# A ring of twelve mask pieces, another order of TensorE's work at both ends, and half of a weight split moved to ScalarE

## The diff under test

The ring has twelve pieces in place of ten. To make room, only pairs 14 and 15 keep x1 in a buffer of their own, and x1 of fourteen pairs goes to DRAM (twelve before); pair 1 joins the pairs that are stored late, and the late stores are issued at other steps. At the start TensorE multiplies pair 0 with its conditioning matrices before it spreads the row of constants, and 14 warming matmuls go. The high part of W2 is rounded half by GpSimd and half by ScalarE (all by GpSimd before), and VectorE takes two more sign pieces in pair 0 and adds the bias of pairs 0 and 1 later. At the end of the first stage the second half of the last difference is summed after the first. In the second stage pair 0 is quantized in quarters, the first of them by VectorE alone, and the last pair is multiplied and stored in parts of 512, 256 and 256 columns.

```diff
-R = 10
+R = 12
...
-ODD_STORED = tuple(range(1, LAST, 2))
-EVEN_STORED = (6, 8)
-LATE_STORED = (0, 2, 4)
-LATE_BODY = {14: 0, 12: 1, 10: 2}
-ON_CHIP = (10, 12, 14)
+ODD_STORED = tuple(range(3, LAST, 2))
+EVEN_STORED = (6, 8, 10, 12)
+LATE_STORED = (0, 1, 2, 4)
+LATE_AT = {(10, 0): 3, (12, 0): 2, (14, 0): 1, (14, 8): 0}
+ON_CHIP = (14,)
...
-DVE_FIRST = (1, 13, 15)
+DVE_FIRST = (1, 3, 5, 13, 15)
...
+LAST_PARTS = (slice(0, HALF), slice(HALF, HALF + QT), slice(HALF + QT, L))
...
+        def last_part(j):
+            return (ab[:, 0, :], ab[:, 1, 0:QT], dif[0][:, 0, 0:QT])[j]
...
+            load_mask(5)
...
-            for i in range(2):
-                cols = slice(i * HALF, (i + 1) * HALF)
-                sp.wait_ge(last_res, i + 1)
+            for j, cols in enumerate(LAST_PARTS):
+                sp.wait_ge(last_res, j + 1)
                 sp.dma_start(out_rows[LAST][:, cols], x1_of(LAST)[:, cols]).then_inc(stored[3], 16)
             for i in range(4):
-                sp.wait_ge(stored[i], 16 * (PAIRS // 4 + (i == 3)))
...
-                for i in range(2):
+                for i in range(1 if t >= CHUNKS - KC else 2):
                     mm = pe.matmul(dif[par][:, i, :], lhs, ring[:, t % R, i * HALF:(i + 1) * HALF],
                                    start=(c == 0), stop=(c == KC - 1))
                 mm.then_inc(sign_used, 1)
+                if t == CHUNKS - 1:
+                    last_difference()
+
+            def last_difference():
+
+                for c in range(KC):
+                    lhs = xs[LAST % 2][:, c, 2:4, :].rearrange("p a r -> p (a r)")
+                    mm = pe.matmul(dif[1][:, 1, :], lhs, ring[:, (CHUNKS - KC + c) % R, HALF:L],
+                                   start=(c == 0), stop=(c == KC - 1))
+                mm.then_inc(last_sum, 1)
...
+            cond_y(0)
             spread_row()
-            keep_warm(6, dif[0][:, 0, :], warm[:])
-            cond_y(0)
-            keep_warm(8, dif[0][:, 0, :], warm[:])
             pe.wait_ge(table_in, 16)
...
-            keep_warm(2, dif[0][:, 0, :], bf16_row)
             pe.wait_ge(rows_sb, 2)
-            for half, there in enumerate([last_dif0_sb, last_dif1_sb]):
-                pe.wait_ge(there, 1)
...
-                        pe.wait_ge(q_sb if k >= KC // 2 else first_q, 1)
+                        if k % 2 == 0:
+                            pe.wait_ge(first_q, k // 2 + 1)
                         for i in range(2):
                             mm = pe.matmul(dst[:, i, :], q8[:, b, k, :], w_bf(k)[:, i * HALF:(i + 1) * HALF],
                                            start=(k == 0), stop=(k == KC - 1))
...
-                pe.wait_ge(q_sb, pair + 1)
+                pe.wait_ge(q_sb, pair)
                 wait(pe, acc_sb, pair - 3)
+                if pair == LAST:
+                    for j, cols in enumerate(LAST_PARTS):
+                        if j == 2:
+                            pe.wait_ge(acc_sb, 13)
+                        for k in range(KC):
+                            mm = pe.matmul(last_part(j), q8[:, b, k, :], w_bf(k)[:, cols], start=(k == 0), stop=(k == KC - 1))
+                        mm.then_inc(last_mm, 1)
+                    continue
                 for i in range(2):
                     for k in range(KC):
                         mm = pe.matmul(dst[:, i, :], q8[:, b, k, :], w_bf(k)[:, i * HALF:(i + 1) * HALF],
                                        start=(k == 0), stop=(k == KC - 1))
-                    if pair == LAST:
-                        mm.then_inc(last_mm, 1)
-                if pair < LAST:
-                    mm.then_inc(mm_done, 1)
+                mm.then_inc(mm_done, 1)
...
+            def weights_high(k):
+                act.wait_ge(w_in[k], 16)
+                nc.scalar.activation(w_hi[:, k, :], w_raw[:, k, :], ACT.Copy).then_inc(w_hi_act, 1)
...
-                    wait(act, odd_stored, 16 * (pair // 2))
+                    wait(act, odd_stored, 16 * (pair // 2 - 1))
...
+                    if s == 0 and p == 1:
+                        weights_high(7)
...
-                    if s == 7 and p in LATE_BODY:
-                        store_late(LATE_BODY[p])
+                    if (p, s) in LATE_AT:
+                        store_late(LATE_AT[p, s])
+                    if p == 0 and s in (9, 12, 15):
+                        weights_high({9: 4, 12: 5, 15: 6}[s])
                     if p > 0 or s + LEAD >= SIGNS_AHEAD:
...
             def round_h2(pair):
-                wait(act, q_sb, pair - 1)
                 src = h2t[:, pair].rearrange("p k r -> p (k r)")
-                parts = [(slice(0, HALF), first_rnd), (slice(HALF, L), rnd_sb)] if pair == 0 else [(slice(0, L), rnd_sb)]
-                for cols, done in parts:
-                    nc.scalar.activation(rnd[:, pair % 2, cols], src[:, cols], ACT.Identity, bias=magic[:, 0:1],
-                                         scale=inv_scale[:, 0:1]).then_inc(done, 1)
+                if pair == 0:
+                    for j in range(1, 4):
+                        cols = slice(j * QT, (j + 1) * QT)
+                        nc.scalar.activation(rnd[:, 0, cols], src[:, cols], ACT.Identity, bias=magic[:, 0:1],
+                                             scale=inv_scale[:, 0:1]).then_inc(first_rnd, 1)
+                    return
+                if pair == 2:
+                    act.wait_ge(first_q, 4)
+                wait(act, q_sb, pair - 2)
+                nc.scalar.activation(rnd[:, pair % 2, :], src, ACT.Identity, bias=magic[:, 0:1],
+                                     scale=inv_scale[:, 0:1]).then_inc(rnd_sb, 1)
...
-            for i in range(2):
-                act.wait_ge(last_mm, i + 1)
-                nc.scalar.activation(acc[:, 1, i * HALF:(i + 1) * HALF], prod[LAST % 4][:, i, :], ACT.Copy)\
+            for j, cols in enumerate(LAST_PARTS):
+                act.wait_ge(last_mm, j + 1)
+                nc.scalar.activation(acc[:, 1, cols], last_part(j), ACT.Copy)\
...
-                dve.wait_ge(w_hi_sb, k + 1)
+                dve.wait_ge(*high_done(k))
...
                 for s in range(STEPS):
-                    if p == 0 and s == 13:
+                    if p == 1 and s == 5:
                         add_bias(0)
+                    if p == 1 and s == 6:
+                        add_bias(1)
+                    if p == 1 and s == 0:
+                        weights_low(7)
...
-                    if p == 0 and s in (1, 2, 4, 6, 8, 11, 14):
-                        weights_low({1: 0, 2: 1, 4: 2, 6: 3, 8: 4, 11: 5, 14: 6}[s])
-                    if p == 1 and s == 0:
-                        weights_low(7)
+                    if p == 0 and s in (0, 1, 3, 5, 10, 13, 15):
+                        weights_low({0: 0, 1: 1, 3: 2, 5: 3, 10: 4, 13: 5, 15: 6}[s])
...
+            dve.wait_ge(last_sum, 1)
+            nc.vector.tensor_copy(last_dif[:, HALF:L], dif[1][:, 1, :]).then_inc(last_dif_dve, 1)
             dve.wait_ge(ht_sb, 2 * LAST + 2)
             abs_max_of(h2t[:, LAST, :, 0:C], LAST)
-
-            dve.wait_ge(sign_used, CHUNKS)
-            nc.vector.tensor_copy(last_dif[:, HALF:L], dif[1][:, 1, :]).then_inc(last_dif1_sb, 1)
...
             def quantize(pair):
                 b = pair % 2
                 wait(dve, mm_done, pair - 1)
                 if pair == 0:
-                    for half, (there, low, done) in enumerate([(first_rnd, first_low, first_q), (rnd_sb, low_sb, q_sb)]):
-                        part = rnd[:, 0, half * HALF:(half + 1) * HALF]
-                        dve.wait_ge(there, 1)
+                    src = h2t[:, 0].rearrange("p k r -> p (k r)")
+                    for j in range(4):
+                        cols = slice(j * QT, (j + 1) * QT)
+                        part = rnd[:, 0, cols]
+                        if j == 0:
+                            nc.vector.tensor_scalar(part, src[:, cols], inv_scale[:, 0:1], MAGIC, ALU.mult, ALU.add)\
+                                .then_inc(own_rnd, 1)
+                            dve.wait_ge(own_rnd, 1)
+                        else:
+                            dve.wait_ge(first_rnd, j)
                         nc.vector.tensor_scalar(part, part, MAGIC + 127.0, MAGIC - 127.0, ALU.min, ALU.max)\
-                            .then_inc(low, 1)
-                        dve.wait_ge(low, 1)
-                        nc.vector.tensor_scalar(q8[:, 0, 4 * half:4 * half + 4].rearrange("p k r -> p (k r)"), part,
-                                                MAGIC, None, ALU.subtract).then_inc(done, 1)
+                            .then_inc(first_low, 1)
+                        dve.wait_ge(first_low, j + 1)
+                        nc.vector.tensor_scalar(q8[:, 0, 2 * j:2 * j + 2].rearrange("p k r -> p (k r)"), part,
+                                                MAGIC, None, ALU.subtract).then_inc(first_q, 1)
+                    nc.vector.tensor_tensor(both[:], xsc[:], const[:, B:B + 1], ALU.mult).then_inc(sc_sb, 1)
```

(66 more changed lines are left out.)

## The program it belongs to

```python
def reference(x, itok, coeff, mask, Wc, W2, b2, w_int, w_scale, bias):
    y = jnp.einsum('bct,bcd->bdt', x, Wc[itok])           # a 64x64 matrix for each batch
    x = x + attn(y)      # FFT autocorrelation, top-6 lags, softmax, weighted shifted sums
    h2 = jnp.einsum('bsi,oi->bso', x, W2) + b2
    h2 = h2 + jnp.einsum('bsi,bio->bso', x, 2 * mask - 1) * coeff[:, None, None]
    scale = abs(h2).max() / 127                           # one maximum over all batches
    q = clip(round(h2 / scale), -127, 127)
    return x + bf16(q @ w_int.T) * bf16(scale * w_scale) + bias
```

## Baseline

| what | value |
|---|---|
| time, median of 3 runs (lowest to highest) | 468.47 us (466.66 to 469.21) |
| the profiled execution: its own time / its span | 466.03 us / 464.2 us |
| busy: TensorE / VectorE / ScalarE | 448.7 / 311.7 / 308.5 us |
| mean DMA rate over the span | 367 GB/s |
| moved by DMA | 170.20 MB |
| chain that ended last, by engine | TensorE 75%, DMA 12%, issue 7%, VectorE 3% |
| the same, DMA of mask pieces alone | 7% |
| DMA share and rate, 22 to 45 us | 1.02, 416 GB/s |
| DMA share and rate, 68.5 to 92 us | 0.96, 385 GB/s |
| DMA share and rate, 115.5 to 139 us | 1.00, 400 GB/s |
| 1 MB load of mask, from issue to landing (median) | 8.9 us |
| load of x1 back from DRAM, from issue to landing (median) | 9.8 us |

### Its profile

One profiled execution on the slowest core, in us unless ns is written; L12 is line 12 of the kernel. 1 busy time (PEld: TensorE's weight loads), 2 busy tenths in 40 slices (PEclk: granted clock), 3 DMA queues, 4 the chain that ended last, 5 costly groups with the idle time before them and its releaser, 6 DMA issues.

```text
span 464.2 us, 5929 instructions
## 1 busy us (share of the span) xinstructions
PE 448.7 (97%) x2081; PEld 318.8 (69%) x2088; DVE 311.7 (67%) x464; ACT 308.5 (66%) x382; POOL 15.7 (3%) x19
## 2 busy tenths in 40 slices
PE   8998799999999999999999999999999999899996
PEld 3465587878787878787777777877787888544442
DVE  0568566767676757575757666756767585778885
ACT  2676476767676777767676857786676656755652
POOL 0326000000000000000000000000000000000000
PEclk9999899999999999999999999999999999999999
DMA  8999999999999999999999999999999996963434
GB/s 289 417 416 413 387 401 364 408 383 419 390 409 380 421 411 417 402 419 393 420 414 418 371 411 413 417 388 402 375 419 405 376 364 261 361 274 137 180 137 182
DMA packets 30973, 170.20 MB, mean 367 GB/s; under 512 B 5715, under 2 KB 5843, under 8 KB 14548
## 3 DMA queue, kind: packets, MB, share of 16 engines
q1 hardware_dynamic: 26530, 154.66, 82.8%
q10 hardware_dynamic: 4402, 15.07, 8.6%
HBM read 155.03 MB, written 14.68 MB: 366 GB/s over the span
## 4 chain that ended last, share of the span: by engine, by line
PE 75%; DMA 12%; issue 7%; DVE 3%; POOL 1%; ACT 1%; POOLq 0%; SPq 0%; DVEq 0%
PE dif L428 20%; PE lin L445 9%; PE lin L446 9%; PE lin L447 9%; DMA ring_i<-in_mask 7%; PE ab L363 5%; PE dif L566 5%; PE lin L566 3%; PE ab L566 3%; DMA w_raw<-in_w2t 3%; PE ab L408 2%; PE ab L401 2%; PE dif L354 2%; DMA x_scratch<-x_late 2%; PE dif L558 1%
## 5 line engine op out<-in xcount | busy, mean ns | idle before, releaser
L616 ACT ACTIVATE ring<-ring_i 128x1024 fp32r<-128x1024 int32 x163 | 165.1, 1052 | 45.3 <-DMA ring_i<-in_mask 44.5
L428 PE MATMUL dif<-ring,xs 128*128 128x512 f32 x512 | 173.5, 422 | 2.1 <-DVE ring L890 1.8
L428 PEld LDWEIGHTS dif<-ring,xs 128*128 128x128 f32 x512 | 89.6, 190 | 27.8 <-issue 7.1
L445 PE MATMUL lin<-w_hi,xw 128*128 128x512 f32 x240 | 94.5, 394 | 3.6 <-DVE w_lo L932 3.6
L446 PE MATMUL lin<-w_lo,xw 128*128 128x512 f32 x240 | 94.5, 394 | 0.0
L447 PE MATMUL lin<-w_hi,xs 128*128 128x512 f32 x240 | 94.2, 392 | 0.0
L890 DVE TENSOR_SCALAR ring<-ring_i 128x1024 fp32r<-128x1024 int32 x93 | 63.9, 694 | 11.3 <-DMA ring_i<-in_mask 10.8
L445 PEld LDWEIGHTS lin<-w_hi,xw 128*128 128x128 f32 x240 | 45.4, 189 | 14.4 <-issue 4.4
L446 PEld LDWEIGHTS lin<-w_lo,xw 128*128 128x128 f32 x240 | 45.2, 188 | 10.2
L447 PEld LDWEIGHTS lin<-w_hi,xs 128*128 128x128 f32 x240 | 45.2, 188 | 10.2
L897 DVE SCALAR_TENSOR_TENSOR h2t<-dif,const,h2t 64x1024 f32<-64x1024 f32 x31 | 39.7, 1279 | 2.1 <-ACT h2t L624 1.3
(11 more groups left out here) (136 smaller groups left out, 477.3 us busy)
## 6 DMA issues: line engine op xcount, KB each, us to landing
ring_i<-in_mask SPq DMA_DIRECT2D x128, 1024.0 KB, 8.9
back<-x_scratch SPq DMA_DIRECT2D x12, 512.0 KB, 9.8
out<-back SPq DMA_DIRECT2D x12, 512.0 KB, 2.6
x_odd<-in_x ACTq DMA_DIRECT2D x8, 512.0 KB, 7.9
w_raw<-in_w2t SPq DMA_DIRECT2D x8, 512.0 KB, 10.2
x_scratch<-x_odd ACTq DMA_DIRECT2D x7, 512.0 KB, 7.6
x_keep<-in_x ACTq DMA_DIRECT2D x5, 512.0 KB, 7.8
x_late<-in_x ACTq DMA_DIRECT2D x3, 512.0 KB, 8.2
```

The source lines that it names most:

```text
L428: mm = pe.matmul(dif[par][:, i, :], lhs, ring[:, t % R, i * HALF:(i + 1) * HALF], start=(c == 0), stop=(c == KC - 1))
L445: pe.matmul(lin[:, i, :], xw[:, k, :], w_hi[:, k, cols], start=(k == 0), stop=False)
L616: nc.scalar.activation(ring[:, t % R, :], ring_i[:, t % R, :], ACT.Copy, scale=2.0, bias=-1.0)\
```

## A guess before measuring

The prediction took TensorE's matmuls to bound the sixteen pairs, with DMA close behind. Start 4, loop 2, second stage 2.5 and last parts 0.5 sum to 9 us of 468.5, so about 459.5 us; range 455.5 to 465.5.

## On the chip

The kernel needs nearly the same time, 0.43% less.

The changed kernel takes 465.24 us (median of 19 runs, 463.76 to 467.66), the kernel before 467.62 us in the same comparison: a ratio of 0.9957, 95% interval 0.9942 to 0.9972. The profiled execution went from 466.03 us to 464.84 us, its span from 464.2 to 463.0 us. About 9 us were forecast; 2.4 us came.

A forecast was written before the change was run, and what follows sets the result against it.

The forecast's parts named there:

- Sixteen pairs are bound by its matmuls ... DMA is close behind it: First stage: TensorE, 23.03 us per free pair, sets the time; DMA, always busy at 400 to 416 GB/s, comes close.
- 4 us of the 6.7 lost at the start: Transposes of pair 0 to pair 1: 6.70 us more than a free pair, of which 4 us would be won.
- The 3 us head start: Start: multiplying pair 0 earlier lets the signs begin about 3 us sooner.
- 2 us in the loop from the ring: Late pairs of the loop: two more ring pieces take up bursts of waits on mask loads, 2 us.
- 2.5 us at the start of the second stage: Quarters, fewer stalls in pair 0, earlier copy of the last difference and the warming matmuls: 2.5 us together.
- The stalls counted in pair 0: Second stage, pair 0: fewer stalls were counted within the 2.5 us, without a size of their own.
- 0.5 us from the smaller last parts: End of the second stage: smaller parts of the last pair give 0.5 us.
- The way to be slower, starved by two more stores: Late pairs: extra stores and late x loads starve the ring, time near 472 us; slower by over 0.5%: chance 0.05.

## Afterwards

### Why the prediction was wrong

The direction was right, the size was not: 459.5 us in a range from 455.5 to 465.5 us was forecast, and 465.24 us was measured against 467.62 us, 2.4 us faster in place of 9. That the time lies just inside the range is luck: the largest term of the sum came out with the other sign. The ratio of 0.9957 lies within 0.5%, which was given a chance of 0.11.

**The main cause.** The largest part of the gain, 4 of 9 us, was to come from the start, and it failed in two ways. The start did not get faster: TensorE's transposes in pair 1, the point by which the start is measured here, came at 66.62 us in place of 65.66, because weights landed later behind one more mask load and held up ScalarE and the signs. And a faster start would not have been worth its length, because over the rest of the first stage the DMA is as full as TensorE, at a share of 1.00 and 402 GB/s from 60 to 365 us before and of 1.01 and 408 GB/s after. When the changed kernel's start was mended (GpSimd rounding all weights, and their loads one mask load further ahead), pair 1 came at 61.52 us, 4.1 us sooner than in the kernel before, as much as was forecast; but pair 14 came at 370.31 us, as it does before (370.22) and after (370.23), and the kernel took 465.49 us. When that kernel had 12.6 MB fewer of mask to load and all else to do, pair 14 came at 364.42 us and the kernel took 457.95 us. Smaller gains were lost in part: by GpSimd's rounding alone, by the loads ahead alone and by both, pair 1 came 1.3, 2.2 and 5.1 us sooner than in the changed kernel, of which 0.5, 1.5 and -0.1 us were left in pair 14 and 0.1, 0.8 and -1.2 us at the first matmul of the second stage. What the change did gain lies behind pair 14: its end part alone, put into the kernel before, took 465.0 us against 466.91 us.

The Trainium skill, page "Perfetto Trace Analysis", section "Roofline", says that a core which is alone on its memory can draw more than its share but is bounded by its 16 DMA engines, at about 435 GB/s. The trace agrees: at a share of 1.0 to 1.03 the stretches of 5 us between 15 and 50 us show 402 to 424 GB/s in the two kernels, all below it.

Point by point:

- *"Sixteen pairs are bound by its matmuls ... DMA is close behind it"*: this is the step that failed. 23.03 us a pair was right, and so was that the DMA is busy nearly all the time (one stretch of the kernel before has 385 GB/s at a share of 0.96); but the sum then counted the DMA as free. A pair loads eight times 1,024 KB of mask and 512 KB of x, and most pairs store 512 KB of x1: 9.4 MB, where 23.03 us at 400 to 416 GB/s carry 9.2 to 9.6 MB. So, by this estimate, the DMA needs as long as TensorE. In seven kernels with all their bytes (the one before, the changed one and five variants) the transposes of pair 14 came between 368.7 and 371.8 us, those of pair 1 between 61.5 and 67.9 us. Six of the seven took 303.6 to 304.6 us from the one to the other, whatever their start between 64.4 and 67.9 us; only the earliest start, 61.52 us, was given back (308.8 us). With the 12.6 MB left out it was 302.1 us. The change even adds bytes: 172.30 MB in place of 170.20, half of the 2.1 MB in the first stage.
- *4 us of the 6.7 lost at the start*: it was 1.0 us worse, the term that missed by most. (The 6.7 takes its two ends from two views that stand 0.16 us apart; within one it is 6.5 us.) The 3 us head start was there (18.34 for 21.30 us), but the weights landed about 3 us later behind one more mask load, ScalarE stood 3.48 us before one of them with signs behind it, and after the waits of 1.80 and 2.61 us TensorE ran a while at a lower granted clock (0.59 to 0.73 in the stretches of 5 us behind them). With the weights ahead alone pair 1 came 2.2 us sooner than in the changed kernel, with GpSimd's rounding alone 1.3 us, with both 5.1 us. So the 4 us could be had, and in the time they did not show.
- *2 us in the loop from the ring*: from pair 1 to pair 14 it took 303.61 us in place of 304.56, 0.95 us, which only made up for the later start. At TensorE's own pace, as with fewer bytes, it is 302.13 us, so no more than 2.4 us could be had there. The ring of twelve alone, in the kernel before, gained nothing (ratio 1.0009, 0.9983 to 1.0035). With the ring of twelve ScalarE's waits for mask loads from 60 to 380 us fell from 33.4 to 19.9 us in the changed kernel, but in the kernel before TensorE had stood still for only 1.4 us of the loop.
- *2.5 us at the start of the second stage*: 1.06 us. From reciprocal to first matmul 0.71 us of the 1.08 forecast; 0.35 us came ahead of the reciprocal; that the earlier copy of the last difference gave them is not shown, as no run has that copy alone. The stalls counted in pair 0 were not there: its 16 matmuls took 3.46 us before (404.56 to 408.02) and 3.46 us after.
- *0.5 us from the smaller last parts*: about 0.1 us, the spans' 1.2 us less 1.06. TensorE and ScalarE do finish the quarter sooner, but VectorE is now the chain: it works without a gap of more than 0.1 us from the first half on, as its timeline at the end of the changed kernel shows.

```profile
458.61 0.69 DVE L1129 TENSOR_TENSOR x_odd<-scaled,x_odd 128x512 f32<-128x512 bf16 x1
...
459.22 0.28 DVE L1126 TENSOR_SCALAR scaled<-acc,both 128x256 bf16<-128x256 bf16 x1
...
459.53 0.43 DVE L1129 TENSOR_TENSOR x_odd<-scaled,x_odd 128x256 f32<-128x256 bf16 x1
459.87 0.28 DVE L1126 TENSOR_SCALAR scaled<-acc,both 128x256 bf16<-128x256 bf16 x1
460.19 0.43 DVE L1129 TENSOR_TENSOR x_odd<-scaled,x_odd 128x256 f32<-128x256 bf16 x1
```

- *The way to be slower, starved by two more stores*: it did not come. With the two more stores and the ring of twelve, put into the kernel before without the rest, the way from pair 1 to pair 14 took 303.87 us, 0.7 us less than before.

### What to carry to other kernels

When the busiest engine and the DMA are both at their limit over a long stretch, a wait removed ahead of that stretch can be worth less than its length, here nothing of 5.1 us: set the bytes over the highest rate that the trace shows beside the engine's own time, before any gain is added up. What lay behind the stretch showed in the time when it was put in alone (the 1.9 us of the end). And a wait for a load should not be put in front of work that another engine needs: here ScalarE stood 3.48 us before one weight that had not landed, with the signs behind it, and TensorE stood 2.61 us.

### What the runs showed that was not expected

- A gain of 5.1 us in TensorE's start (GpSimd rounding all weights, and their loads one mask load further ahead) was given back to within 0.1 us. There the DMA moved 397 to 402 GB/s in later pairs (227 to 273 us, share 1.01), where the changed kernel has 409 to 416 GB/s in the same stretches. With the loads ahead alone, the same bytes and a start 2.9 us later, pair 14 came 1.6 us sooner (368.73 us) and the time was 464.28 us in place of 465.49. So the number of bytes alone does not set the end of the stage; why the rate is lower at the same share was not settled.
- A wait can cost TensorE more than its length: after one of 2.61 us in the changed kernel the matmuls started 0.43 us apart for some 6 us before they were 0.23 us apart again, while after one of 1.79 us the granted clock stayed at 1.00.
- GpSimd's rounding of one 128x1024 piece took 1.04 us in some places and 3.55 us in another (kernel before, at 39.97 us, with VectorE busy beside it; that VectorE is the reason is not shown); ScalarE's took 1.05 us each time.
